# A selective-scan block on eight cores: the first section's start re-staged, its constants packed, short decays made four deep

## What was changed

It touches only how the first section and the 512-position chunks are staged.

- Nine small constants come as one tensor and one DMA (`v_pack`), and three others as a second (`v_diag`), ahead of the loads of x; before they were 13 small DMAs, 11 of them behind the loads of x.
- VectorE makes the convolution's diagonals between the casts of x, not after the first norm. The first u matmul waits for the quarters of xn one by one.
- The u part of W_in was cast into SBUF and stored from there to HBM ahead of the scan (16 DMAs of 256 KB). Now it is cast a second time from the float32 input straight to HBM, by GpSimd's DMAs issued beside units 8 to 38. The casts of the gate's part wait until the u part has landed.
- B and C are stored ahead of u, and loaded ahead of all other loads; u's stores follow them.
- Groups 0 and 1 of the first chunk are copied and multiplied by VectorE straight into r_g (`group_direct`), not stored to HBM and loaded.
- `rd` has eight delta fills first; 4 of its 38 steps are ahead of the scan, and the first 24 units carry 14 steps.
- In chunks of 512, the two decay tiles are used as four halves, and ScalarE makes decays up to 3 units ahead of the scan instead of 1.

```diff
--- before
+++ after
...
-RD_FILLS = [("d", k) for k in range(4)]
-for _k in range(G - 4):
-    RD_FILLS += [("r", _k), ("d", _k + 4)]
-RD_FILLS += [("r", _k) for _k in range(G - 4, G)]
+PACK_AT = {}
+PACK = 0
+for _name, _n in (("c", FT), ("A", G * NS), ("gam", FT), ("bet", FT), ("biu", G), ("bdt", G), ("bout", FT), ("b1", HT),
+                  ("b2", FT)):
+    PACK_AT[_name] = (PACK, PACK + _n)
+    PACK += _n
+RD_FILLS = ([("d", _k) for _k in range(8)] + [(_q, _k + (8 if _q == "d" else 0)) for _k in range(8) for _q in ("r", "d")]
+            + [("r", _k) for _k in range(8, G)])
 RD_AT = {q: _i for _i, q in enumerate(RD_FILLS)}
-RD_LOAD = [max(0, RD_AT["r", _j] - 5, RD_AT["r", _j - 3] + 1 if _j >= 3 else 0) for _j in range(G)]
-RD_EARLY = 7
+RD_LOAD = [max(5, RD_AT["r", _j] - 5, RD_AT["r", _j - 3] + 1 if _j >= 3 else 0) for _j in range(G)]
+RD_EARLY = 4
...
+SLOW, SLOW_STEPS = 24, 14
+FIRST_STEPS = STEPS["rd"] - RD_EARLY + 2 * STEPS["in"]
 BESIDE = []
-for _u in range(GU):
-    BESIDE.append(share(FRONT[:GU], GU, _u))
+for _u in range(SLOW):
+    BESIDE.append(share(FRONT[:SLOW_STEPS], SLOW, _u))
+for _u in range(GU - SLOW):
+    BESIDE.append(share(FRONT[SLOW_STEPS:FIRST_STEPS], GU - SLOW, _u))
 for _u in range(3 * GU):
-    BESIDE.append(share(FRONT[GU:], 3 * GU, _u))
+    BESIDE.append(share(FRONT[FIRST_STEPS:], 3 * GU, _u))
...
-    c_A = sb("c_A", [128, G * NS], F32)
+    c_pack = sb("c_pack", [128, PACK], F32)
+    def packed(name):
+        return c_pack[:, PACK_AT[name][0]:PACK_AT[name][1]]
+    c_A = packed("A")
     c_Dd = sb("c_Dd", [128, G * 128], BF16)
     c_Wx = sb("c_Wx", [128, G * XD], BF16)
...
+    def decay_tile(u):
+        if LENGTH[u // GU] == SS:
+            return ps_dA[u % 2][:]
+        h = u // 2 % 2
+        return ps_dA[u % 2][:, h * 512:(h + 1) * 512]
+    def wait_group(eng, j):
+        if j < 2:
+            eng.wait_ge(s_gu, j + 1)
+        else:
+            eng.wait_ge(s_g[j % 2], 16 * (j // 2))
...
-        for dst, src in ((p_vc, v_c), (c_A, A_log_t)):
-            sp.dma_start(out=dst[:], in_=src).then_inc(s_first, 16)
+        sp.dma_start(out=c_pack[:], in_=v_pack).then_inc(s_first, 16)
+        sp.dma_start(out=pr_f[:, 0:128 + 5 * G], in_=v_diag).then_inc(s_const, 16)
+        sp.dma_start(out=p_rows, in_=v_rows).then_inc(s_const, 16)
         for q in range(4):
             sp.dma_start(out=r1f[:, q * 1024:(q + 1) * 1024],
                          in_=xs[0, :, 2 * q:2 * q + 2, :].rearrange("p f t -> p (f t)")).then_inc(s_xp[q], 16)
-        for dst, src in ((p_eye, v_eye), (p_rows, v_rows), (p_taps, v_taps), (p_D, v_D), (c_gam, v_gamma),
-                         (c_bet, v_beta), (c_biu, v_b_in_u), (c_44b, v_b_dt), (p_bout, v_b_out), (c_b1h, v_b1),
-                         (p_b2, v_b2)):
-            sp.dma_start(out=dst[:], in_=src).then_inc(s_const, 16)
...
+            sp.wait_ge(s_taps, 1)
+            sp.wait_ge(s_modmm, 1)
+            for h in range(2):
+                sp.dma_start(out=win_bf.rearrange("p (g k) -> p g k", k=PAIR)[:, 8 * h:8 * h + 8, 1024:1536],
+                             in_=r_g[h][:].rearrange("p (g k) -> p g k", k=512)).then_inc(s_tapst, 16)
             sp.wait_ge(s_t2, 4)
             sp.dma_start(out=t2_hbm[0], in_=b_t2[:]).then_inc(s_t2st, 16)
-            sp.wait_ge(s_taps, 1)
-            for h in range(2):
-                sp.dma_start(out=win_bf.rearrange("p (g k) -> p g k", k=PAIR)[:, 8 * h:8 * h + 8, 1024:1536],
-                             in_=r_g[h][:].rearrange("p (g k) -> p g k", k=512)).then_inc(s_winst, 16)
-            for j in range(G):
-                sp.wait_ge(s_win[j], 16)
-                sp.dma_start(out=win_bf[:, j * PAIR:j * PAIR + 1024], in_=w_u0[j]).then_inc(s_winst, 16)
-            for q in range(4):
-                sp.wait_ge(s_u0, 4 * q + 4)
-                sp.dma_start(out=g_hbm[0][4 * q:4 * q + 4, :, 2, :].rearrange("g p t -> p g t"),
-                             in_=r1[:, 4 * q * SEC:(4 * q + 4) * SEC].rearrange("p (g t) -> p g t", t=SEC)
-                             ).then_inc(s_sust[q], 16)
             sp.wait_ge(s_xd, 1)
             sp.dma_start(out=bc_hbm[0][0, :, :], in_=b_B).then_inc(s_bcst, 16)
             sp.dma_start(out=bc_hbm[0][1, :, :], in_=b_C).then_inc(s_bcst, 16)
+        def store_u(q):
+            sp.wait_ge(s_u0, 4 * q + 4)
+            sp.dma_start(out=g_hbm[0][4 * q:4 * q + 4, :, 2, :].rearrange("g p t -> p g t"),
+                         in_=r1[:, 4 * q * SEC:(4 * q + 4) * SEC].rearrange("p (g t) -> p g t", t=SEC)
+                         ).then_inc(s_sust[q], 16)
...
+                if s == 1 and j == 0:
+                    sp.wait_ge(s_wu, 16 * G)
...
-        sp.wait_ge(s_winst, 16 * (G + 2))
+        sp.wait_ge(s_tapst, 32)
         sp.wait_ge(s_bcst, 32)
         for q in range(2):
             load_B(0, q)
             load_C(0, q)
         for p, i in EARLY:
             bg(p, i)
-        load_g(0)
         for q in range(2, 8):
             load_B(0, q)
             load_C(0, q)
+        for q in range(4):
+            store_u(q)
         for u in range(NU + 8):
             j, n = divmod(u, NS)
             c, g = divmod(j, G)
-            if n == 5 and j + 1 < NCH * G:
+            if n == 5 and 2 <= j + 1 < NCH * G:
                 load_g(j + 1)
-            if n == 12 and c == 0:
-                load_gate(g)
+            if n == 1 and 1 <= j <= G:
+                load_gate(j - 1)
...
+        def ahead(v, u):
+            c = v // GU
+            return 1 if LENGTH[c] == SS or (c >= 1 and u < c * GU) else 3
         def decay(u):
             j, n = divmod(u, NS)
             g = j % G
+            c = j // G
             if n == 0:
-                act.wait_ge(s_g[j % 2], 16 * (j // 2 + 1))
-            if u >= 2:
+                wait_group(act, j)
+            if LENGTH[c] == SS or (c >= 1 and u % GU < 2):
                 act.wait_ge(s_scan, u - 1)
-            t = LENGTH[j // G]
-            act.activation(ps_dA[u % 2][:, 0:t], r_g[j % 2][:, 0:t], AF.Exp, scale=c_A[:, g * NS + n:g * NS + n + 1]
+            elif c >= 1 or u >= 4:
+                act.wait_ge(s_scan, u - 3)
+            act.activation(decay_tile(u), r_g[j % 2][:, 0:LENGTH[c]], AF.Exp, scale=c_A[:, g * NS + n:g * NS + n + 1]
                            ).then_inc(s_dA, 1)
         before_scan()
         for p, i in EARLY:
             bg(p, i)
-        decay(0)
+        made = 0
         for u in range(NU + 8):
             j, n = divmod(u, NS)
-            if u + 1 < NU:
-                decay(u + 1)
+            while made < NU and made <= u + ahead(made, u):
+                decay(made)
+                made += 1
...
-            for q in range(4):
-                dve.wait_ge(s_xp[q], 16)
-                dve.tensor_copy(r2[:, q * 1024:(q + 1) * 1024], r1f[:, q * 1024:(q + 1) * 1024]).then_inc(s_xb, 1)
-            dve.wait_ge(s_const, 16 * N_CONST)
+            dve.wait_ge(s_const, 32)
...
+            def tap_diagonals(j0, j1):
+                for j in range(j0, j1):
+                    for k in range(4):
+                        d = dve.tensor_scalar(w_taps0[j][:, k * 128:(k + 1) * 128], c_eye[:],
+                                              p_taps[:, 4 * j + k:4 * j + k + 1], None, op0=OP.mult)
+                if j1 == G:
+                    d.then_inc(s_taps, 1)
+            for q, (j0, j1) in enumerate(((0, 2), (2, 7), (7, 12), (12, G))):
+                tap_diagonals(j0, j1)
+                dve.wait_ge(s_xp[q], 16)
+                dve.tensor_copy(r2[:, q * 1024:(q + 1) * 1024], r1f[:, q * 1024:(q + 1) * 1024]).then_inc(s_xb, 1)
...
-            for j in range(G):
-                for k in range(4):
-                    d = dve.tensor_scalar(w_taps0[j][:, k * 128:(k + 1) * 128], c_eye[:],
-                                          p_taps[:, 4 * j + k:4 * j + k + 1], None, op0=OP.mult)
-            d.then_inc(s_taps, 1)
...
+        def group_direct(g):
+            if g == 0:
+                dve.wait_ge(s_tapst, 32)
+            u = r1[:, g * SEC:(g + 1) * SEC]
+            dve.wait_ge(s_dl, g + 1)
+            dve.tensor_copy(r_g[g][:, 0:SEC], r3[:, g * SEC:(g + 1) * SEC])
+            dve.tensor_tensor(r_g[g][:, SEC:2 * SEC], r3[:, g * SEC:(g + 1) * SEC], u, OP.mult)
+            dve.tensor_copy(r_g[g][:, 2 * SEC:3 * SEC], u).then_inc(s_gu, 1)
         def rd(i):
             f0 = F0[("rd", 0)]
             for k in range(G // 2):
+                if k == 0 and i in (RD_AT["d", 0] + 3, RD_AT["d", 1] + 3):
+                    group_direct(i - 3)
...
-                    if j == 0:
-                        pe.wait_ge(s_xn, 4)
                     pe.wait_ge(s_win[j], 16)
                     if j >= 3:
                         pe.wait_ge(s_uraw, j - 2)
                     for k in range(FT):
+                        if j == 0 and k % 2 == 0:
+                            pe.wait_ge(s_xn, k // 2 + 1)
...
+        def cast_u(j):
```

(47 more changed lines are left out.)

## The program it belongs to

```python
mod = (_silu(L0_c) @ L0_wmod).reshape(...)          # sa, ca, ga, sb, cb, gb
h = _layernorm(x) * (1 + ca) + sa
# block 1 (selective scan), on h
xn = _layernorm(h, ln_gamma, ln_beta)
u, res = jnp.split(xn @ W_in + b_in, 2, axis=-1)
u = silu(causal_conv4(u) + conv_b)
dt, Bm, Cm = jnp.split(u @ W_x, [64, 80], axis=-1)
delta = softplus(dt @ W_dt + b_dt)
# for each of 2048 channels and 16 states: h = exp(delta*A)*h + delta*u*B ; y += h*C
y = _selective_scan(u, delta, -exp(A_log), Bm, Cm, D)
x = x + ga * ((y * silu(res)) @ W_out + b_out + h)
# block 2 (quantized MLP 1024 -> 4096 -> 1024), gated by gb
x = x + gb * ffn(_layernorm(x) * (1 + cb) + sb)
```

## Where the time went without the edit

| | |
|---|---|
| time, median of 3 runs | 4129.19 us (4123.83, 4129.19, 4237.35) |
| profiled execution | 4132.53 us; span of its slowest core 4131.0 us |
| cores of that execution | 4104.9 to 4131.0 us, granted clock 0.806 to 0.815 |
| busy share of the span | DVE 85%, PE 68%, POOL 64%, ACT 63% |
| DMA | 600.47 MB moved, mean 145 GB/s |
| VectorE's slices (40, tenths) | 3259988698998899899999999999999999999930 |

### Profiler output for the unedited kernel

One profiled execution on the slowest core, in us unless ns is written; L12 is line 12 of the kernel. 1 busy time (PEld: TensorE's weight loads), 2 busy tenths in 40 slices (PEclk: granted clock), 3 DMA queues, 4 the chain that ended last, 5 costly groups with the idle time before them and its releaser, 6 DMA issues.

```text
span 4131.0 us, 54145 instructions; the slowest of 8 cores (4104.9 to 4131.0 us)
## 1 busy us (share of the span) xinstructions
PE 2802.0 (68%) x11536; PEld 1072.2 (26%) x11536; DVE 3510.1 (85%) x3351; ACT 2606.0 (63%) x3459; POOL 2660.3 (64%) x2383
## 2 busy tenths in 40 slices
PE   2556748357466347467688786957569687796969
PEld 1212213022022113122233232313124233342424
DVE  3259988698998899899999999999999999999930
ACT  2467776776867576766684756655757484766733
POOL 1047675576766776776787887776778787665610
PEclk7767869578587569678789897979779888897989
DMA  9443456544444835633445354733335436354545
GB/s 168 141 115 123 154 151 177 161 134 149 154 149 149 181 110 169 185 109 112 150 128 186 101 163 122 224 107 118 123 117 160 156 113 199 113 147 148 154 139 158
DMA packets 254303, 600.47 MB, mean 145 GB/s; under 512 B 24832, under 2 KB 127840, under 8 KB 245792
## 3 DMA queue, kind: packets, MB, share of 16 engines
q1 hardware_dynamic: 243280, 571.12, 44.6%
q0 software_dynamic: 10704, 25.90, 4.2%
HBM read 490.43 MB, written 140.77 MB: 153 GB/s over the span
## 4 chain that ended last, share of the span: by engine, by line
PE 30%; issue 25%; DVE 19%; ACT 14%; DMA 6%; POOL 2%; SPq 2%; DVEq 1%; ACTq 0%; POOLq 0%
DVE b_h L1255 11%; PE ps_w L1485 9%; ACT ps_dA L937 5%; DVE r_bt L1222 4%; PE ps_w L1459 4%; PE ps_w L1499 4%; PE ps_y L1528 3%; PE ps_w L1414 3%; PE ps_w L1408 2%; POOL r_tmp L1603 2%; DMA r_w<-wout_bf 2%; ACT b_u L846 1%; ACT b_s L850 1%; DMA b_u<-xs 1%; ACT r_yg L953 1%
## 5 line engine op out<-in xcount | busy, mean ns | idle before, releaser
L1603 POOL TENSOR_TENSOR r_tmp<-b_h,b_C 128x1024 bf16<-128x1024 f32 (+1 forms) x1280 | 2224.0, 1737 | 854.9 <-DVE r_bt L1222 783.7
L1255 DVE TENSOR_TENSOR_SCAN b_h<-ps_dA,st_h,r_bt 128x1024 f32<-128x1024 f32 (+1 forms) x1280 | 2451.5, 1915 | 176.7 <-ACT ps_dA L937 142.5
L937 ACT ACTIVATE ps_dA<-r_g,c_A 128x1024 f32<-128x1024 bf16 (+1 forms) x1280 | 1205.8, 943 | 707.6 <-DVE b_h L1255 701.0
L1528 PE MATMUL ps_y<-r_tmp,c_eye 128*128 128x512 bf16 x2048 | 789.9, 455 | 751.5 <-POOL r_tmp L1603 610.3
L1222 DVE TENSOR_TENSOR r_bt<-r_g,b_B 128x1024 bf16<-128x1024 bf16 (+1 forms) x1280 | 753.0, 588 | 4.6 <-DMA r_g<-g_hbm 4.4
L1599 POOL COPY st_h<-b_h 128x1 f32<-128x1 f32 x1024 | 397.0, 388 | 415.0 <-DVE b_h L1255 331.1
L1485 PE MATMUL ps_w<-b_t,r_w 128*128 128x512 bf16 x2048 | 487.3, 388 | 20.7 <-ACT b_t L889 16.9
L1528 PEld LDWEIGHTS ps_y<-r_tmp,c_eye 128*128 128x128 bf16 x2048 | 182.6, 102 | 1206.6 <-issue 1099.6
L1499 PE MATMUL ps_w<-b_u,r_w 128*128 128x512 bf16 x2048 | 476.9, 382 | 0.0
L1408 PE MATMUL ps_w<-b_u,r_w 128*128 128x512 bf16 x896 | 233.7, 408 | 82.3 <-DVE b_s L1123 77.7
L1485 PEld LDWEIGHTS ps_w<-b_t,r_w 128*128 128x128 bf16 x2048 | 203.4, 100 | 275.7 <-issue 49.0
(11 more groups left out here) (175 smaller groups left out, 2638.6 us busy)
## 6 DMA issues: line engine op xcount, KB each, us to landing
r_w<-win_bf SPq DMA_DIRECT2D x112, 640.0 KB, 5.0
r_w<-w1q_bf SPq DMA_DIRECT2D x128, 512.0 KB, 4.0
r_w<-w2q_bf SPq DMA_DIRECT2D x128, 512.0 KB, 4.1
r_g<-g_hbm SPq DMA_DIRECT2D x48, 1024.0 KB, 6.0
g_hbm<-b_u SPq DMA_DIRECT2D x128, 256.0 KB, 2.7
r_w<-wout_bf SPq DMA_DIRECT2D x64, 512.0 KB, 4.3
b_u<-xs SPq DMA_DIRECT2D x32, 512.0 KB, 8.6
g_hbm<-b_u SPq DMA_DIRECT2D x32, 512.0 KB, 3.5
```

The costliest lines, as they stand in the source:

```text
L937: act.activation(ps_dA[u % 2][:, 0:t], r_g[j % 2][:, 0:t], AF.Exp, scale=c_A[:, g * NS + n:g * NS + n + 1]).then_inc(s_dA, 1)
L1255: dve.tensor_tensor_scan(r_h[u % 3][:, 0:t], ps_dA[u % 2][:, 0:t], r_bt[u % 3][:, 0:t], st_h[:, col:col + 1], op0=OP.mult, op1=OP.add).the ...
L1528: mm = pe.matmul(ps_y[:, hh * 512:(hh + 1) * 512], c_eye[:], r_tmp[v % 4][:, hh * 512:(hh + 1) * 512], start=(n == 0), stop=False)
L1603: pool.tensor_tensor(r_tmp[v % 4][:, 0:t], r_h[v % 3][:, 0:t], b_C16[:, o:o + t], OP.mult).then_inc(s_tmp, 1)
```

## On the chip

The edit saved 1.5% of the run time.

The changed kernel takes 4061.93 to 4072.35 us; its ratio to the kernel before is 0.9845, with a 95% interval from 0.9811 to 0.988. The profiled execution took 4066.85 us, against 4132.53 before, so the slowest core ends 66 us sooner. The mean of the eight cores' spans went from 4117.4 to 4042.8 us, 75 us less. That mean differs between executions of one kernel: two others of the changed kernel have 4047.9 and 4051.9 us, two others of the kernel before 4110.7 and 4124.2, so that pairs of them give from 59 to 81 us. (Some executions have one die at a lower clock; none of those is used for a time here, except that for the kernel with the constants and diagonals alone the cores of a die that kept its clock are read.)

A forecast was written before the change was run, and what follows sets the result against it. Stages follow one another until the first scan, then VectorE is nearly full, so the start's gain shifts the rest. Terms 33 + 21 + 13 + 12 + 4 = 83 us; 4129 less 83 gives 4046 us, range 4012 to 4092.

The forecast's parts named there:

- first term: Before the modulated input: packed constants ahead of x take constants and diagonals off the path; gain 33 us, at most 38.
- feared crowding of the weight loads: At the start: the diagonals' store competes with the loads of W_in, whose last groups may arrive just in time.
- second term: From B and C to the first scan: 32 us become 11, a gain of 21.
- third term: Gate steps beside the first scans: 44 units instead of 31 run beside the fill chain; gain 13 us.
- theory that the queue's order alone did it: SyncE's queue before delta's first stores: clearing it cuts the wait under 6 us; unit 32 comes 20 to 29 us sooner.
- unlikely way to a slower kernel: Gate steps: late casts, second u cast and stores crowd queues, holding VectorE about 90 us more; time 4135 us.
- fourth term: VectorE's waits for ScalarE's decays: making them further ahead gains 12 us in the first chunk, 4 in the last.

## Review

### Why the prediction was right in its sum's largest part and missed the gate stage

**The main cause of the measured outcome.** The kernel is faster because its first scan starts 59.3 us sooner (118.1 against 177.4 us, mean over the cores), and because what follows keeps its length: on the slowest core VectorE works for 3458.6 of the 3953 us from the first scan on before, and for 3461.2 of 3945 after. Of the 59.3 us, 27.7 come with the constants packed ahead of x and the diagonals moved off the path alone, measured on four cores; that kernel also ended 28.4 us sooner on them (25 us over four such sets of cores of each kernel), so a shift of the start does reach the end. The other 31 came with the rest of the start's re-staging; how they divide among B and C stored and loaded first, the two groups made in place and the stores of the u part left out was not tried.

**The first term, the constants, was right.** It was read from two waits of the kernel before: VectorE stood 31.36 us for the last of 11 small DMAs behind the loads of x, and TensorE stood 38.35 us after the modulation. The prediction took 33 us, with 38 as the bound, since the modulated input cannot come before the modulation's matmuls end. The trace shows 36 at x_dbl (110.29 against 146.24). The feared crowding of the weight loads did not hold TensorE: after its start the u phase ran at the same 3.02 us for each group.

**The second term, from x_dbl to the first scan, was right.** 32.0 us before; the prediction estimated 11 and a gain of 21. The trace shows 9.8 us (110.29 to 120.04) and a gain of 22. The first two terms made 54, and 59.3 were measured over all cores.

**The third term is the step that failed.** The prediction said that 44 units instead of 31 would run beside the gate steps, and took half of 13 x 2 us as a gain, 13 us. Instead the gain fell by 4.6 us from the first scan to unit 44 (59.3 to 54.7), and 3.6 us of what the decays made ahead bring are already in this, so the term itself lost 8. The gain rose to 83.9 us at unit 8, mainly since the kernel before stood still ahead of its unit 4 (17.6 us from one scan to the next, 11.43 of them a wait for one store on the slowest core), and fell to 56.5 at unit 9: there lies a longer standstill, 29.0 us from one scan to the next, in most of which no engine computes. It has two causes, and each was taken away in a run. Eight delta fills now come first, and the fifth needs a slot back whose store stands in SyncE's queue behind 16 loads of B and C and four stores of u; with eight of those loads and the u stores put behind it, unit 9 came 10.0 us sooner. And the gate part's casts are issued beside units 0 to 7, while one issue of SyncE took up to 4.90 us instead of 0.46; with the order as it was and the casts moved to units 12 to 35, unit 9 came 16.5 us sooner. With both, 25.8. The theory that the queue's order alone did it fell: the order was worth 10 of the 29 us. What the prediction's sum put at nothing is what the stores and casts that now follow the start do to the first units.

The Trainium skill, "DMA: Bandwidth & Descriptors", section "Issuing engines are not separate DMA queues", says that DMAs started by the scalar, sync or gpsimd engine end up on the same 16 DMA engines and interleave. The runs agree for the casts that GpSimd issues and the stores of SyncE: its four u stores took 13.58 us to issue beside the casts, and 5.20 us with the casts moved away.

**What the standstill cost in the end is about half of its length.** With it gone, 12.9 of the 25.8 us were left at unit 44, and the cores' mean ended 16.0 us sooner. From the first scan to unit 44 the gain over the kernel before then grew by 9 us (58.3 to 67.6), where the prediction had 13, and up to 3.6 of the 9 belong to the decays made ahead. So something of the third term's mechanism was there, 6 to 9 us, and the standstill, which the prediction named only as the unlikely way to a slower kernel, took it back. Most of the other 12.9 us went at one place: between units 19 and 20 VectorE now waited 9.3 us in the mean over the cores for group 0's gate, whose load took 18.0 us from issue to landing, against 4.8 in the changed kernel. The casts had only moved, to units 12 to 35, and the DMA engines' busy share stayed at 0.98 to 1.05 from 150 to 200 us on core 3; that the casts slowed this load is likely, and was not tried alone.

**The fourth term, the decays ahead, was too large by 6 us or more.** The prediction took 12 us in the first chunk and 4 in the last. With decays one ahead again, the kernel lost 6.6 us by the end of the first chunk, 5.7 in the last, and 10.0 at the end (6 by the means of several executions). VectorE's wait for decays from 190 to 720 us fell from 34.4 to 4.0 us, but other waits took most of its place: against the kernel with decays one ahead, three other waits of VectorE for ScalarE grew by 23 us together. In the last chunk the kernel before had 17.5 us of such waiting, and the prediction was a little too careful there.

**What stays open.** The terms as measured are 59.3 to the first scan, -4.6 to unit 44, and 6.6 of the decays' 10.0 behind it, 61 us together where the prediction had 83, while the cores' mean gained 74.6 in the profiled pair. The other 13 us lie between the scans: the gain grows from 54.7 at unit 44 to 71.3 at unit 255, of which decays ahead explain 3 (6.6 less 3.4), falls to 57.0 at unit 768, and returns to 75.3 at the last. The change also deals the phases' steps out differently (250 instead of 256 of them in the first chunk); this was not tried alone. But 13 us is also no more than what executions of one kernel differ by: the mean spans of three of the kernel before are 4110.7 to 4124.2 us, and of three of the changed kernel 4042.8 to 4051.9, so it is not shown that there is a further gain at all. The same holds for the slowest core, which is the metric: it gained 66 us in the profiled pair, where the mean gained 75, since it lies 22.5 us above the mean after and 13.6 before; in two other executions of the changed kernel it lies 12.5 and 18.9 above.

### What to carry to other kernels

A gap ahead of a loop in which one engine is nearly always busy passes to the end nearly whole; read it as a sum of waits, each with its own releaser, and take the bound from the next thing that would be waited for. When the start is pulled forward, write down for each in-order queue what now stands ahead of the first store that gives a slot back, and what traffic runs beside it: work moved out of the start or packed closer behind it (here the stores of u, the casts) lands in the first units of the loop. A standstill in which no engine computes can have more than one cause, so take the causes away one by one and then together, and look where the traffic that was moved lands next: here, it seems, on the load of the first gate. A shift of a few microseconds is better read at an early unit of every core than at the end, where executions of the same kernel differ by 9 to 14 us in their mean.

### What the runs showed of the hardware that was not expected

SyncE's time to issue one DMA is no constant. In the changed kernel the first four loads of B and C took 0.38 to 0.47 us each, and the twelve later ones, of the same shape in the same queue, 0.47 to 4.90 us. A queue of 16 equal loads that reads as 7 us of issue took 30 us (113.04 to 143.34), and everything behind it in the queue came that much later, even stores that had nothing to do with it. How full the DMA engines are does not tell it alone: their busy share was 0.83 to 0.98 from 120 to 160 us here, and 0.98 to 1.05 from 140 to 170 us in the kernel with the queue cleared and the casts moved, where SyncE's DMAs took 0.32 to 0.92 us each to issue on the same core. What does set the time of an issue is not shown.

A transfer's way from issue to landing stretches in the same manner: the load of group 0's gate took 4.8 us in the changed kernel and 18.0 us with the casts of W_in issued beside units 12 to 35 (means over the cores).
